# Two-layer attention and mixture kernel on 8 cores: order of TensorE's work at the start and in the first turns, and when the expert weights are split

## The chip, the cores and the metric

The kernel runs as one launch on the 8 cores of one Trainium2 chip, without any exchange between them: each core computes 128 rows of the output (one half of a sequence of 256 tokens; it computes the first layer for the whole sequence, since the second layer's keys need it). The metric is the device time of the slowest core in microseconds (us).

## The reference, cut to what matters

Two layers over x of shape 4 x 256 x 512, each of the form x + attention(norm(x)) * silu(mixture(norm(x))).

```python
xn = _layernorm(x)
s = attention(xn, wq, wk, wv, wo)            # 32 heads of 16, causal, rotary
sel = argmax(softmax(xn @ gate_w.T + gate_b))  # one of 8 experts for each token
g = silu(xn @ expert_w[sel].T + expert_b[sel]) # each expert 512 x 512
x = x + s * g
xn = _layernorm(x)
s = gqa_attention(xn, w_qkv, b_qkv, w_dense, b_dense)  # 32 query heads, 8 kv heads
g = silu(lora_mixture(xn))                   # top 2 of 4, rank 16
x = x + s * g
```

## The kernel before, in words

**Split operands.** Most matmuls run in float16 with each operand split in two, a high part and the rest (low part), and take three products (high by high, high by low, low by high) over 4 chunks of 128 rows, which makes 12 steps (STEPS) of 128 x 512. A weight comes from memory as float32 in pieces of 128 x 1024 elements (512 KB; a few are smaller). For each piece ScalarE writes the high part (line 547) and VectorE then the low part (line 754); both go through the pieces strictly in one order, each by its own calls split(up_to), which do all pieces below that number. Counted from 0: pieces 0 and 1 are the query weight (used as float32, never split), 2 the small router weights, 3 and 4 the key weight, 5 and 6 the value weight, 7 and 8 expert 0, 9 and 10 expert 1, and so on to 21 and 22 for expert 7; 23 and 24 the output weight w_o0, 25 the biases, 26 the second layer's key/value weight, 27 and 28 its query weight. The list split_by (before the helpers in build) holds the numbers 9 to 26, so that split(split_by[j]) does all pieces below 9 + j. SyncE issues the loads in the same order, 11 pieces ahead and then each when the piece that used its slot has its low part.

**Each engine has its own written-out program.** The lists start_pe, start_act, start_dve and start_pool name the jobs of the start; run0 (lines 516, 694, 1096 and 1569, one for each engine) is the first layer's loop; between_* and run1 are the later parts. Engines meet at semaphores alone, and each does its list in order.

**The start.** Tokens come in two tiles of 128. turn(0, t) transposes tile t of the normalised x on TensorE (line 1410); ScalarE copies it out twice (float32 times a scale, line 559, and the float16 high part, line 561), VectorE writes the low part (line 902). queries0 (two halves, 4 float32 matmuls each, line 1205) projects tile 0's queries, proj(0,1,0) tile 1's. proj(0,t,1) and proj(0,t,2) are keys and values (line 1194) and wait for the low parts of their weight pieces. After a query or key projection ScalarE multiplies with the rotary tables (lines 573, 574), VectorE adds (line 947, "rope"), then stack: ScalarE writes the high part (line 594), GpSimd the low part (line 502); again: VectorE copies the high part a second time (line 937). natural writes the untransposed x in two parts for the gather (lines 612 and 907). small and choose find each token's expert, ranks gives each token its slot in an order sorted by expert, and the matrix perm, of zeros and ones, does the sorting. keep_warm issues matmuls whose result nobody reads.

**The first layer's loop (run0).** There are 8 turns k, each for one group of 4 heads. In turn k TensorE turns the queries with their maxima (line 1227), computes the scores of group k+1 in three banks (line 1279 and others), turns queries and keys of group k+2, computes the transposed scores of group k (lines 1294 to 1309), then "unit" k: the 12 matmuls of expert k over the sorted tokens (line 1214), then the values of group k-1 (lines 1336 to 1340). ScalarE copies the turned queries (line 667, qmT), does one split, copies, takes the exponentials twice (line 678 in float16, line 686 in float32), and does a second split. GpSimd subtracts the two (line 513, "p_lo"). VectorE finds two of the maxima (line 1054), splits, finds the third, copies, splits, and adds unit k into the result (line 983), then scales the output of group k-1 (lines 1064, 1072). In odd turns from 3 on a chunk of attention outputs is transposed into the bank that the unit uses, and the unit waits for VectorE's low part of it (line 1087).

Pieces by turn before: ScalarE 8 and 9, later 10 and 11, in turn 0; then in turn k piece 2k+10 in its first split and 2k+11 in its second. VectorE 8 and 9 in turn 0, 10, 11 and 12 in turn 1, then 2k+9 in its first and 2k+10 in its second. Unit k needs piece 2k+8. In turn 7 TensorE first does out0(1), 9 of the 12 steps of the output projection of tile 1, which needs pieces 23 and 24, and only then unit 7, the values of group 6, unit 8 (the shared last one), the values of group 7 and the rest of the output projection:

```python
                    if k + 1 == GROUPS:
                        job(out0_bank(1), "out0", 1)
                    job(0, "expert", k)
```

```python
                elif kind == "out0":
                    t, = at
                    pe.wait_ge(s["w_lo"], halves(until["o0"]))
```

**Around turn 0.** Before the loop TensorE does half of proj(0,1,2), turns group 0, does sel and gather 0 and 1 (line 1470: the sorted tokens, high and low part, each copied out to xs, lines 602 and 917), two banks of scores of group 0, turns group 1, the third bank, and the other half of proj(0,1,2). In turn 0 the job chosen transposes perm and the choice of expert (lines 1481 and 1484) into the bank that proj(0,1,2) used, after the transposed scores and ahead of unit 0; ScalarE copies them out (lines 607, 608, permT and chosenT), which is needed only at the loop's end. GpSimd's first p_lo waits for these transposes, as it writes over perm.

## Time and profile before

| what | us |
|---|---|
| device time, three runs: median (lowest, highest) | 174.46 (174.28, 184.31) |
| the profiled execution's own time | 175.4 |
| its span, slowest core (core 5) | 172.9 |
| spans of the 8 cores | 171.3, 170.9, 171.2, 169.0, 171.0, 172.9, 170.9, 167.3 |
| busy in the span, core 5: TensorE matmul, VectorE, ScalarE, GpSimd | 135.8, 125.8, 107.2, 58.0 |

The profile is of one execution and shows core 5, the slowest; the other cores can be asked as well. Its span runs from the first to the last instruction; the time that is measured is 2.5 us longer (175.4 against 172.9). In a row of a timeline the columns are: start and duration in us, engine, line of the kernel, operation, what is written and what is read, count, and in brackets the idle time ahead of it with what ended it. PE is TensorE, DVE VectorE, ACT ScalarE, POOL GpSimd.

### The profile page before, as it was taken

To read this page: it belongs to the slowest core of one execution; us is meant where nothing else is said; L and a number is where in the kernel's file an instruction comes from. 1 tells how busy PE (TensorE), PEld (TensorE's weight loads), DVE (VectorE), ACT (ScalarE), POOL (GpSimd) and SP (SyncE) were. 2 spreads that over 40 slices of the span, in tenths; PEclk is the share of its full clock that TensorE was granted. 3 is DMA by queue.
4 is the path that set the end of the run, shared out by engine and by line. 5 is a ranking of instruction groups with operands and counts; after the bars stand their busy time and mean duration, and the time that the engine had idled before them with its cause. 6 is when DMAs were issued, how large, how long until landed. Compare 5 with 4: busy or idle time off the path is not lost.

```text
span 172.9 us, 3403 instructions; the slowest of 8 cores (167.3 to 172.9 us)
## 1 busy us (share of the span) xinstructions
PE 135.8 (79%) x1270; PEld 78.3 (45%) x1270; DVE 125.8 (73%) x252; ACT 107.2 (62%) x151; POOL 58.0 (34%) x59
## 2 busy tenths in 40 slices
PE   7599898995989959995984999958857848760960
PEld 2244343752547536572752355325644545540530
DVE  6737999896398895988686646999649455679533
ACT  3039837689898996999599334232497665981110
POOL 8500326200607246060633306012310845674000
PEclk9879899997899999999999699999999978997585
DMA  4899999200006626262343700000000000000001
GB/s 128 261 319 307 348 330 318 105 2 4 0 13 229 166 93 230 45 201 64 121 140 120 280 13 4 0 0 0 0 4 0 0 4 0 0 4 2 0 0 61
DMA packets 5199, 16.92 MB, mean 98 GB/s; under 512 B 704, under 2 KB 832, under 8 KB 5184
## 3 DMA queue, kind: packets, MB, share of 16 engines
q1 hardware_dynamic: 5184, 16.72, 30.3%
q8 instruction: 10, 0.16, 0.4%
q14 instruction: 5, 0.04, 0.1%
HBM read 16.45 MB, written 0.26 MB: 97 GB/s over the span
## 4 chain that ended last, share of the span: by engine, by line
PE 46%; DVE 28%; issue 11%; ACT 7%; POOL 3%; DMA 3%; SPq 0%; DVEq 0%; POOLq 0%; ACTq 0%
PE psBW L1214 14%; PE psS L1194 5%; DVE w_all L754 5%; DVE qs L1054 4%; DVE w_o L754 3%; DMA x<-in_x 3%; PE psO L1340 2%; PE psO L1338 2%; PE psO L1336 2%; PE psS L1279 2%; PE psT L1227 2%; DVE p L947 2%; PE psS L1205 2%; PE psT L1214 2%; PE psBW L1410 1%
## 5 line engine op out<-in xcount | busy, mean ns | idle before, releaser
L513 POOL TENSOR_TENSOR p_lo<-p,p_his 128x1536 f16<-128x1536 f32 (+1 forms) x7 | 18.8, 2684 | 33.2 <-ACT p L686 33.2
L1054 DVE TENSOR_REDUCE qs<-psS 128x2 f16<-128x512 f32 (+1 forms) x40 | 26.2, 690 | 3.0 <-PE psS L1279 1.8
L1214 PE MATMUL psBW<-w_all,xs 128*128 128x512 f16 x96 | 24.7, 412 | 4.3 <-DVE aT L1087 3.5
L754 DVE SCALAR_TENSOR_TENSOR w_all<-slots,w_all 128x1024 f16<-128x1024 f32 x15 | 21.0, 1400 | 0.2 <-ACT w_all L547 0.2
L678 ACT ACTIVATE p_his<-psBW 128x1536 f16<-128x1536 f32 (+1 forms) x14 | 17.8, 1269 | 4.0 <-PE psBW L1309 4.0
L686 ACT ACTIVATE p<-psBW 128x1536 f32<-128x1536 f32 (+1 forms) x16 | 19.9, 1241 | 0.2
L1194 PE MATMUL psS<-w_o,aT 128*128 128x512 f16 x36 | 12.1, 474 | 8.9 <-DVE w_o L754 7.6
L1214 PEld LDWEIGHTS psBW<-w_all,xs 128*128 (+1 forms) x96 | 9.8, 105 | 17.9 <-issue 9.5
L513 POOL TENSOR_TENSOR w_o<-p,p_his 128x1536 f16<-128x1536 f32 (+1 forms) x4 | 11.0, 2742 | 17.0 <-ACT p L686 17.0
L547 ACT ACTIVATE w_all<-slots 128x1024 f16<-128x1024 f32 x15 | 15.8, 1052 | 0.0
L983 DVE SCALAR_TENSOR_TENSOR ffn<-psBW,mine,ffn 128x512 f32 (+1 forms) x8 | 6.0, 751 | 13.4 <-PE psBW L1214 13.4
L1336 PE MATMUL psO<-vs,p_his 128*128 128x17 f16 x144 | 12.4, 172 | 0.1
L1336 PEld LDWEIGHTS psO<-vs,p_his 128*128 128x128 f16 x144 | 11.6, 97 | 1.7 <-issue 0.6
L1338 PE MATMUL psO<-vs,p_his 128*128 128x16 f16 x144 | 12.3, 171 | 0.0
L1338 PEld LDWEIGHTS psO<-vs,p_his 128*128 128x128 f16 x144 | 11.4, 97 | 1.3 <-issue 0.3
L667 ACT ACTIVATE qmT<-psT 128x512 f16<-128x512 f16 (+1 forms) x16 | 7.8, 490 | 5.9 <-PE psT L1227 5.8
L1064 DVE RECIPROCAL recip<-psO 128x8 f32<-128x8 f32 (+1 forms) x16 | 3.1, 194 | 9.5 <-PE psO L1340 9.5
L1227 PE MATMUL psT<-ident,qs 128*128 128x128 f16 x80 | 8.4, 219 | 1.6 <-ACT qmT L667 0.7
L1277 PE MATMUL psS<-mask_qk,identb 128*128 128x256 bf16 x32 | 9.0, 280 | 0.9 <-issue 0.8
L1194 PEld LDWEIGHTS psS<-w_o,aT 128*128 128x128 f16 x36 | 3.6, 110 | 13.0 <-DVE w_o L754 7.9
L502 POOL TENSOR_TENSOR qs<-p,qs 128x512 f16<-128x512 f32 (+1 forms) x4 | 3.9, 974 | 15.7 <-ACT qs L594 15.7
L1227 PEld LDWEIGHTS psT<-ident,qs 128*128 128x128 f16 x80 | 5.3, 98 | 6.7 <-ACT qmT L667 2.8
(249 smaller groups left out, 346.1 us busy)
## 6 DMA issues: line engine op xcount, KB each, us to landing
slots<-in_w_exp SPq DMA_DIRECT2D x12, 512.0 KB, 5.8
slots<-in_w_qkv SPq DMA_DIRECT2D x5, 512.0 KB, 8.1
slots<-in_w_o SPq DMA_DIRECT2D x4, 512.0 KB, 4.1
w_qkv<-in_w_exp SPq DMA_DIRECT2D x3, 512.0 KB, 13.5
slots<-in_w_q SPq DMA_DIRECT2D x2, 512.0 KB, 4.9
x<-in_x SPq DMA_DIRECT2D x2, 256.0 KB, 4.0
w_o<-in_w_qkv SPq DMA_DIRECT2D x1, 512.0 KB, 10.7
w_o<-in_w_exp SPq DMA_DIRECT2D x1, 512.0 KB, 11.5
```

The costliest lines, as they stand in the source:

```text
L513: pool.tensor_tensor(low_place(x)[:, 0:w], exact_place(x)[:, 0:w], high_place(x)[:, 0:w], ALU.subtract).then_inc(s["p_lo"], 1)
L547: act.activation(dst[:, 0], src, ACT.Copy, scale=WS).then_inc(s["w_hi"], 1)
L678: act.activation(high_place(x), src, ACT.Exp, scale=scale).then_inc(s["p_hi"], 1)
L686: act.activation(exact_place(x), src, ACT.Exp, scale=scale).then_inc(s["p32"], 1)
L754: dve.scalar_tensor_tensor(out=dst[:, 1], in0=src, scalar=WS, in1=dst[:, 0], op0=ALU.mult, op1=ALU.subtract).then_inc(s["w_lo"], 1)
L1054: dve.tensor_reduce(out, src, AX.X, ALU.max, negate=True).then_inc(s["s_max"], 1)
L1194: last_ = pe.matmul(out, lhs[:, i, c, at], w[:, j, c, lo:lo + out.shape[1]], start=start and (c, i, j) == steps[0], stop=(c, i, j) == step ...
L1214: last_ = pe.matmul(out, xs[i][c][:, at], w[:, j, c, :], start=(c, i, j) == steps[0], stop=(c, i, j) == steps[-1])
L1227: last = pe.transpose(tT[:, at:at + P], q[:, t, h:h + 2, :].rearrange("p h k -> p (h k)"), ident16[:])
L1277: pe.matmul(bank[:, :, P:SEQ], identb[:], mask_qk[:].unsqueeze(1).broadcast_to([P, 2, P]), start=True, stop=False, skip_group_check=True)
L1336: pe.matmul(o_ps[:, i, h, :], high_place(x)[:, at:at + P], vs[l][:, kt, v, 0:HD + 1], start=kt == 0, stop=False, skip_group_check=True)
L1338: pe.matmul(o_ps[:, i, h, 0:HD], high_place(x)[:, at:at + P], vs[l][:, kt, v, HD + 1:VW], start=False, stop=False, skip_group_check=True)
```

## The change

In words:

- **Start.** TensorE transposes the second tile ahead of the first tile's queries, with one keep_warm matmul in place of two. VectorE splits piece 4 ahead of natural. The second copies (again) of the keys, two of the four, go from VectorE to ScalarE: again(0,1) ahead of stack(0,1,1), again(1,1) ahead of the values' high part of tile 0. The semaphore they shared becomes two.
- **Ahead of the loop.** TensorE does 8 of the 12 steps of proj(0,1,2) first, in place of 6, and gather 1 after turning group 1, in place of before the scores of group 0.
- **Turn 0.** TensorE does unit 0 ahead of chosen. The two copies of chosen go from ScalarE to VectorE, behind its addition of unit 0.
- **Splits.** ScalarE: 8 and 9 in turn 0 and nothing behind its exponentials; 10, then 11 and 12 in turn 1; from turn 2 on piece 2k+9 in the first split and 2k+10 in the second. VectorE: 8 and 9 in turn 0, 10 alone in turn 1, 11 and 12 in turn 2's first split and 13 in its second, from turn 3 on 2k+8 in the first and 2k+9 in the second. What is left comes in the split up to kv1: for ScalarE pieces 25 and 26 behind turn 7, for VectorE 24, 25 and 26 in turn 7. TensorE's program has no other change, so out0(1) still waits for piece 24.

The diff, cut to its core (unchanged lines mostly left out):

```diff
@@ -301,13 +301,13 @@
-        start_pe = [("turn", 0, 0), ("keep_warm", 2), ("queries0", 0), ("turn", 0, 1), ("queries0", 1), ("proj", 0, 1, 0), ("small", 0), ("proj", 0, 0, 1),
+        start_pe = [("turn", 0, 0), ("keep_warm", 1), ("turn", 0, 1), ("queries0", 0), ("queries0", 1), ("proj", 0, 1, 0), ("small", 0), ("proj", 0, 0, 1),
                     ("proj", 0, 1, 1), ("ranks",), ("proj", 0, 0, 2)]
         start_act = [("turn", 0, 0), ("turn", 0, 1), ("weights", 4), ("natural",), ("proj", 0, 0, 0), ("weights", 5), ("stack", 0, 0, 0), ("proj", 0, 1, 0), ("weights", 7),
-                     ("stack", 0, 1, 0), ("proj", 0, 0, 1), ("stack", 0, 0, 1), ("proj", 0, 1, 1), ("stack", 0, 1, 1), ("proj", 0, 0, 2), ("weights", 8)]
-        start_dve = [("turn", 0, 0), ("flags",), ("turn", 0, 1), ("weights", 4), ("proj", 0, 0, 0), ("natural",), ("weights", 5), ("again", 0, 0), ("proj", 0, 1, 0),
+                     ("stack", 0, 1, 0), ("proj", 0, 0, 1), ("stack", 0, 0, 1), ("proj", 0, 1, 1), ("again", 0, 1), ("stack", 0, 1, 1), ("again", 1, 1), ("proj", 0, 0, 2), ("weights", 8)]
+        start_dve = [("turn", 0, 0), ("flags",), ("turn", 0, 1), ("weights", 4), ("proj", 0, 0, 0), ("weights", 5), ("natural",), ("again", 0, 0), ("proj", 0, 1, 0),
                      ("small", 0), ("choose", 0), ("weights", 6), ("proj", 0, 0, 1), ("weights", 7), ("again", 1, 0), ("proj", 0, 1, 1), ("ranks",),
-                     ("again", 0, 1), ("again", 1, 1), ("proj", 0, 0, 2), ("weights", 8)]
+                     ("proj", 0, 0, 2), ("weights", 8)]
@@ -324,7 +324,7 @@
-        OFF_PE = ("gates", "add", "weights", "choose", "split_y", "late_values")
+        OFF_PE = ("again", "gates", "add", "weights", "choose", "split_y", "late_values")
@@ -337,7 +337,7 @@
         START_BANK = {("queries0", 0): 2, ("queries0", 1): 2, ("turn", 0, 0): 0, ("turn", 0, 1): 1, ("proj", 0, 0, 0): 2, ("proj", 0, 1, 0): 4, ("small", 0): 3, ("proj", 0, 0, 1): 5, ("proj", 0, 1, 1): 6,
-                      ("ranks",): 2, ("proj", 0, 0, 2): 1, ("keep_warm", 2): 6}
+                      ("ranks",): 2, ("proj", 0, 0, 2): 1, ("keep_warm", 1): 6}
@@ -595,17 +595,20 @@
                         act.activation(dst[..., j * HD:(j + 1) * HD], stacked(l, part, lo, hi), ACT.Copy).then_inc(s["qk_again1"], 1)
+                elif kind == "again":
+                    t, part = at
+                    m = number0(t, part)
+                    dst = stacks(0, t, part)
+                    act.wait_ge(s["qk_hi0"], m + 1)
+                    act.activation(dst[..., HD:2 * HD], dst[..., 0:HD], ACT.Copy).then_inc(s["k_again0"], 1)
                 elif kind == "gather" and at[0] == 0:
                     last.then_inc(s["xs_hi"], 1)
-                elif kind == "chosen":
-
-                    act.wait_ge(s["chosen_T"], 1)
-                    act.activation(permT[:], half[:, 0:TILES * SEQ].rearrange("p (t n) -> p t n", t=TILES), ACT.Copy, scale=XS * WS).then_inc(s["permT"], 1)
-                    act.activation(chosenT[:], half[0:EXPERTS, TILES * SEQ:(TILES + 1) * SEQ], ACT.Copy, scale=XS).then_inc(s["chosenT"], 1)
                 elif kind == "natural":
@@ -698,7 +701,7 @@
                     with_maxima(these[k])
-                    split(split_by[2 * k + 2 - (k == 0)])
+                    split(split_by[max(2 * k + 1 - (k == 1), 1)])
                     if k + 2 < GROUPS:
@@ -707,9 +710,8 @@
                     softmax(these[k], 1)
-                    if k == 0:
-                        job(6, "chosen")
-                    split(split_by[2 * k + 3])
+                    if k:
+                        split(split_by[2 * k + 2])
                 split(until["kv1"])
@@ -910,6 +912,12 @@
                     shares(ps)
+                elif kind == "chosen":
+                    half = ps.bitcast(F16)
+                    dve.wait_ge(s["chosen_T"], 1)
+                    dve.tensor_scalar(permT[:], half[:, 0:TILES * SEQ].rearrange("p (t n) -> p t n", t=TILES), XS * WS, None, ALU.mult).then_inc(s["permT"], 1)
+                    dve.tensor_scalar(chosenT[:], half[0:EXPERTS, TILES * SEQ:(TILES + 1) * SEQ], XS, None, ALU.mult).then_inc(s["chosenT"], 1)
                 elif kind == "gather" and at[0] == 1:
@@ -931,10 +939,10 @@
                     m = number0(t, part)
-                    dst, j = stacks(0, t, part), 1 if part == 1 else 2
+                    dst = stacks(0, t, part)
                     dve.wait_ge(s["qk_hi0"], m + 1)
-                    dve.tensor_copy(dst[..., j * HD:(j + 1) * HD], dst[..., 0:HD]).then_inc(s["qk_again0"], 1)
+                    dve.tensor_copy(dst[..., 2 * HD:3 * HD], dst[..., 0:HD]).then_inc(s["q_again0"], 1)
                 elif kind == "gates":
@@ -1107,7 +1115,7 @@
                         chunk_lo(these[k - 2])
-                    split(split_by[2 * k + (k > 0)])
+                    split(split_by[2 * k])
                     if k + 1 < GROUPS:
@@ -1116,10 +1124,12 @@
                         job(6, "proj", 0, 1, 2)
-                    split(split_by[2 * k + 2 - (k == 0)])
+                    split(split_by[2 * k + 1 - (k == 1)])
                     if k + 1 == GROUPS:
                     job(0, "expert", k)
+                    if k == 0:
+                        job(6, "chosen")
                     if k:
@@ -1232,7 +1242,8 @@
                     pe.wait_ge(s["qk_lo0"], 2 * TILES)
-                    pe.wait_ge(s["qk_again0"], 2 * TILES)
+                    pe.wait_ge(s["q_again0"], TILES)
+                    pe.wait_ge(s["k_again0"], TILES)
                     pe.wait_ge(s["cleared0"], 1)
@@ -1423,12 +1434,12 @@
                             for at_lo, at_hi, late_ in ((0, STEPS // 2, 1), (STEPS // 2, STEPS, 0)):
-                                if lo <= at_lo and at_hi <= hi:
+                                if lo < at_hi and at_lo < hi:
                                         pe.wait_ge(s["xt_lo0"], t + 1)
-                                    last_ = product(ps, xT, t, w_all[:, part], 0, part=(at_lo, at_hi))
+                                    last_ = product(ps, xT, t, w_all[:, part], 0, part=(max(lo, at_lo), min(hi, at_hi)))
                         else:
@@ -1568,17 +1579,17 @@
-                job(6, "proj", 0, 1, 2, hi=STEPS // 2)
+                job(6, "proj", 0, 1, 2, hi=STEPS - 4)
                 turn_qk(these[0])
                 job(3, "gather", 0)
-                job(5, "gather", 1)
                 pe.wait_ge(s["first"], 1)
                 turn_qk(these[1])
+                job(5, "gather", 1)
                 scores(these[0], 2, 3)
-                job(6, "proj", 0, 1, 2, lo=STEPS // 2)
+                job(6, "proj", 0, 1, 2, lo=STEPS - 4)
                 for k in range(GROUPS):
@@ -1595,11 +1606,11 @@
                         scores(these[k + 1], 2, 3)
-                    if k == 0:
-                        job(6, "chosen")
                     if k + 1 == GROUPS:
                     job(0, "expert", k)
+                    if k == 0:
+                        job(6, "chosen")
                     if k:
                 job(7, "expert", EXPERTS)
```

## Rows read from the trace of the kernel before

**Rows 1.** The cores, with span and mean granted clock.

```profile
core 0: 171.3 us, clock 0.928
...
core 5: 172.9 us, clock 0.919
...
core 7: 167.3 us, clock 0.947
```

**Rows 2.** The page, part 4, the chain that ended last, by engine.

```profile
PE 46%; DVE 28%; issue 11%; ACT 7%; POOL 3%; DMA 3%; SPq 0%; DVEq 0%; POOLq 0%; ACTq 0%
```

**Rows 3.** Timeline of TensorE, core 5: units 3, 4 and 6.

```profile
64.91 2.76 PE L1214 MATMUL psBW<-w_all,xs 128*128 128x512 f16 x12 [1.78 <-DVE aT L1087]
...
71.36 2.75 PE L1214 MATMUL psBW<-w_all,xs 128*128 128x512 f16 x12
...
86.32 2.75 PE L1214 MATMUL psBW<-w_all,xs 128*128 128x512 f16 x12
```

**Rows 4.** Timeline of TensorE, core 5, turns 0 and 1.

```profile
40.83 0.40 PE L1481 MATMUL psO<-ident,p_lo 128*128 128x128 f16 x4 [1.77 <-DVE vs L883]
...
41.36 4.45 PE L1214 MATMUL psBW<-w_all,xs 128*128 128x512 f16 x12
...
49.50 2.76 PE L1214 MATMUL psBW<-w_all,xs 128*128 128x512 f16 x12 [0.73 <-DVE w_all L754]
```

**Rows 5.** Timeline of VectorE, core 5, turn 7.

```profile
92.45 2.35 DVE L754 SCALAR_TENSOR_TENSOR w_o<-slots,w_o 128x1024 f16<-128x1024 f32 x2
95.65 1.72 DVE L754 SCALAR_TENSOR_TENSOR bias<-slots,bias 128x512 f16<-128x512 f32 x1 [0.85 <-ACT bias L547]
```

**Rows 6.** Timeline of TensorE, core 5, turn 7.

```profile
94.86 2.90 PE L1194 MATMUL psS<-w_o,aT 128*128 128x512 f16 x9 [2.59 <-DVE w_o L754]
97.55 3.70 PE L1214 MATMUL psBW<-w_all,xs 128*128 128x512 f16 x12
```

**Rows 7.** Timeline of TensorE, core 5, start: second half of the queries.

```profile
12.06 1.88 PE L1205 MATMUL psS<-slots,p_his 128*128 128x512 f32 x4
```

**Rows 8.** Timeline of VectorE, core 5, start: piece 4, then two second copies.

```profile
18.17 2.18 DVE L754 SCALAR_TENSOR_TENSOR w_all<-slots,w_all 128x1024 f16<-128x1024 f32 x1
...
28.52 1.46 DVE L937 COPY ks<-ks 128x512 f16<-128x512 f16 x2
```

**Rows 9.** Timeline of ScalarE, core 0, start: piece 3.

```profile
13.01 1.06 ACT L547 ACTIVATE w_all<-slots 128x1024 f16<-128x1024 f32 x1 [0.37 <-DMA slots<-in_w_qkv]
```

**Rows 10.** Timeline of ScalarE, core 5, start: high part of the values.

```profile
28.37 0.61 ACT L578 ACTIVATE vs<-psS 128x512 f16<-128x512 f32 x1
```

**Rows 11.** Timeline of VectorE, core 5: pieces in turns 4, 5, 6.

```profile
70.47 1.22 DVE L754 SCALAR_TENSOR_TENSOR w_all<-slots,w_all 128x1024 f16<-128x1024 f32 x1
...
76.93 2.12 DVE L754 SCALAR_TENSOR_TENSOR w_all<-slots,w_all 128x1024 f16<-128x1024 f32 x1
...
85.88 1.22 DVE L754 SCALAR_TENSOR_TENSOR w_all<-slots,w_all 128x1024 f16<-128x1024 f32 x1
```

**Rows 12.** Timeline of GpSimd, core 5, p_lo of turn 4.

```profile
74.86 3.10 POOL L513 TENSOR_TENSOR p_lo<-p,p_his 128x1536 f16<-128x1536 f32 x1 [5.29 <-ACT p L686]
```

**Rows 13.** Timeline of ScalarE, core 5, turn 7.

```profile
90.75 1.05 ACT L547 ACTIVATE w_o<-slots 128x1024 f16<-128x1024 f32 x1
...
93.65 1.45 ACT L686 ACTIVATE p<-psBW 128x1536 f32<-128x1536 f32 x1
94.98 0.63 ACT L547 ACTIVATE bias<-slots 128x512 f16<-128x512 f32 x1
```

**Rows 14.** Timeline of GpSimd, core 5, turn 7.

```profile
95.17 1.64 POOL L513 TENSOR_TENSOR w_o<-p,p_his 128x768 f16<-128x768 f32 x1 [3.00 <-ACT p L686]
```

**Rows 15.** Windows, cores 0 and 7: busy by engine, then granted clock (PEclk).

```profile
core 0: us, PE busy (x) PEld busy (x) DVE busy (x) ACT busy (x) POOL busy (x), PEclk, DMA share, GB/s
94.50:98.00 3.50, 3.50 (x11) 1.15 (x10) 2.40 (x2) 0.46 (x1) 0.72 (x1) 0.54 0.88 300
...
94.50:98.00 3.50, 3.50 (x49) 2.08 (x48) 2.13 (x3) 0.00 (x0) 0.00 (x0) 1.00 0.72 212
```

## What the change should do to the time: the prediction, made before the run

> **What bounds the kernel now.** I read the cores first: seven spans lie between 167.3 and 171.3 us, and core 5 alone needs 172.9 [rows 1]. The time measured with this profile is 175.4, so 2.5 us lie around the span. Then the chain of waits: no single engine holds it. TensorE has 46% of it, VectorE 28% [rows 2], so what an edit is worth has to be read turn by turn. In the timelines two places matter most. The first is turn 0: TensorE stands 1.77 us until the values' low part has left the bank that the transposes want; only then come the transposes and unit 0, and unit 0 takes 4.45 us on this core where unit 4 takes 2.75 [rows 3, 4]. The second is turn 7: TensorE has been idle for some 2.6 us when out0(1) starts at 94.86, right behind VectorE's w_o pieces (23 and 24), which end at 92.45 + 2.35 = 94.80 [rows 5, 6]. Behind it TensorE has work without a gap to the gates of the first layer, so what is late there is late at the end.
>
> **Start.** Tile 1's transposes wait for x alone, and that is there in time. Today the first half of the queries stands in front, and the second half starts at 12.06 and ends at 13.94 [rows 7]; the eight matmuls then run in one stretch and end within 0.2 us of that, so TensorE itself gains nothing. ScalarE gets tile 1 some 2.7 us earlier and can do the router weights, piece 3 (as soon as it lands) and natural before the queries are done. Its rotary multiplication then starts behind the queries (14.2), some 1.2 us earlier than now. Piece 4's low part, now 18.17 to 20.35 behind natural [rows 8], comes at 17.3: 16.05 when ScalarE has its high part, plus 1.2. natural takes the place beside GpSimd's subtraction, so VectorE is through with both 0.9 us earlier on core 5. On core 0 ScalarE waits for the landing of piece 3 until 13.01 [rows 9]; there all ScalarE times stay, and piece 4, now ahead of natural, waits 0.2 us for its high part: a loss of 0.2. VectorE is dense from there to about 30, so this shift (between -0.9 and +0.2) is carried on. keep_warm's missing matmul costs nothing, as transposes stand in its place.
>
> **Second copies.** VectorE loses two copies of 1.46 us together [rows 8]. ScalarE gains two; the nearest row is the cast of as many elements for the values, 0.61 us [rows 10]. The first lies in a gap of ScalarE. The second stands in front of the values' high part and piece 7, and these move by 0.6; VectorE waits for both. VectorE therefore reaches its copy of the turned keys of group 0 no earlier than by the start's shift. I put the gain at 0 (bounds: 1.4 gained, 0.6 lost; the value sits near the lower one since VectorE's next two jobs both wait for ScalarE).
>
> **Gather 1 later.** Scores of group 0 can start at VectorE's key copy, as now. But gather 1 (1 us of matmuls) now stands ahead of the third bank, so the third maximum comes 0.6 us later, and VectorE's copies of gather 1 behind it too. With the start's shift that is 0 on core 5 and 0.6 to 0.8 late on core 0.
>
> **Turn 0 and 1.** Unit 0 no longer waits for the values but for piece 8, whose low part is done at 39.3 on core 5; with about 0.5 us from a low part to the unit (unit 1 now starts so: the row with 0.73 of idle time, [rows 4]) it starts at 39.8 in place of 41.36. The wait ahead of it is 1.1 in place of 1.77, and I take it that the clock stays up, so it lasts 2.75, not 4.45. Transposes, the turned queries and ScalarE's copy of them follow at once, since ScalarE has two pieces and two copies less in between. What is late next is piece 10: VectorE adds unit 0 until 43.3, does chosen's copies (0.9; bounds 0.4 and 1.4, from key copies of 0.41 with half the partitions and four PSUM casts of 1.40), two maxima (1.3), and piece 10 (1.2), until 46.6. Unit 1 starts at 47.0 in place of 49.50: -2.5 on core 5. On core 0 the clock is up today at unit 0 (its unit 0 lasts 2.76), and the start gives nothing: of the 2.5 only 0.2 are left.
>
> **Turns 2 and 3.** In turn 2 VectorE has two pieces (11, 12) between its maxima, and unit 2 needs the second. From unit 1's start: unit and values 3.1, addition and scaling 1.3, maxima 1.3, pieces 2.35, then 0.2 to 0.5 to the unit: 8.1 where it is 6.5 now. So unit 2 loses 1.6. Turn 3 gives 0.9 back: VectorE's piece now takes 2.12 as GpSimd's p_lo runs beside it (the twin in turn 5: 76.93 with 2.12 beside 74.86 with 3.10 [rows 11, 12]), and p_lo hangs on the scores, not on the unit, so it is over by then. At unit 3 core 5 is 1.7 early, core 0 is 0.3 late.
>
> **Turns 4 to 6.** Unit k needs piece 2k+8, and VectorE now does that between the maxima of the same turn. Now unit 4 starts at 71.36, while VectorE's piece in that place runs from 70.47 to 71.69 [rows 3, 11]; with the lag the unit starts at 72.0, 0.65 later. In odd turns the unit waits for the chunk behind that piece anyway, so nothing is added, and the 0.65 of turn 4 goes into the p_lo stall of turn 5, whose end stays. Turn 6 has the same delay, 1.1 (86.32 against 87.1 and the lag), but turn 7 has no such stall: scores and exponentials follow by the same.
>
> **Turn 7, the term that decides.** Now ScalarE does piece 24 at 90.75, ahead of both exponentials, and the piece behind them is the bias at 94.98 [rows 13]. One later in each turn makes 23 the piece in front and 24 the one behind. out0(1) needs 24. ScalarE is through with it at 94.98 + 1.05 = 96.03; GpSimd's last p_lo runs from 95.17 to 96.81 [rows 14], and the bias shows what VectorE does beside it: it starts at 95.65 and ends 0.57 behind GpSimd, 1.72 in place of some 0.68 [rows 5]. Piece 24 would end at 96.75 + 1.2 = 97.95, and out0(1) start at 98.0 in place of 94.86: 3.15 lost (without the stall 2.4), and 1.1 from turn 6 on top.
>
> The Trainium skill (SBUF — State Buffer, Who interferes with whom) says the pair of ports that VectorE and GpSimd share is held for a whole instruction, by whichever came first. By that VectorE would block p_lo, not be blocked, wherever ScalarE's piece were ready first; here p_lo starts 0.9 ahead, so the sum is that with the stall.
>
> The wait ahead of out0(1) grows from 2.6 to about 5.7. The clock granted on core 0 from 94.5 to 98 is 0.54, so mostly at 1.2 GHz, and 1.00 on core 7 [rows 15]. The loss is in the present time: 21 matmuls of out0(1) and unit 7 take 2.90 and 3.70 [rows 6], some 1.6 more than at 2.4 GHz throughout. I take it as unchanged; bounds are 1.6 gained and 2.7 lost (all 21 at twice the warm spacing; 12 in 2.75 make that 0.216).
>
> The Trainium skill (TensorE: Matmul & The Clock Gate, What's actually happening) calls the throttled clock the default that only activity lifts; by it the longer wait makes a slow start here certain and a longer slow stretch likely: the last rival below.
>
> **Sum.** Core 5: -1.7 + 1.1 + 3.15 = +2.6, a span of 175.5. Core 0: +0.3 + 1.1 + 3.15 = +4.6, a span of 175.9. Four more cores have spans like core 0's. With 2.5 around the span: 178.4 us, 3.0 over the profiled execution's 175.4 and 3.9 over the median of 174.46, or 2.3%. Within 2% is about what a measurement of this kernel can tell from no change; that bound lies at 177.95.
>
> **Rivals.**
> 1. *The front gains more, the loss at turn 7 stays.* VectorE's 1.46 come through whole, and every core gains 2.5 to 3 by unit 3. For it: VectorE is dense from 20 to 30 us. Against: ScalarE's copy stands ahead of the jobs it waits for. 178.4 - 2.8 = 175.6. Chance 0.22.
> 2. *Faster.* The stall of VectorE beside p_lo is the one mechanism: the pieces' shift frees not only turn 3 but turns 5 and 7, since VectorE meets p_lo after it is over. Each gives 0.9, and in turn 7 the stall of 0.75 goes; with core 5's 2.5 of turn 0 kept that is -1.7 - 1.8 - 0.75 + 4.25 = 0 against the median; it turns faster once the exponentials in turn 6 come as early as now (1.1 more) and the clock stays up at out0(1) (1.6): 171.8. It decides where more than 4.2 come in ahead of turn 7. Against it: p_lo in turns 4 and 6 hangs on the same scores as the maxima. Chance 0.05.
> 3. *Clock.* out0(1) and unit 7 run at 1.2 GHz throughout: 8.9 in place of 6.2 to 6.6 from start to end, 2.4 more: 180.8. For it: the wait is more than twice as long. Against: the clock comes back after a few us of work in every stretch of the trace. Chance 0.18.
>
> **How the numbers follow.** The forecast, 178.4, has 0.55, with its own range from 177.0 to 179.8 (the bounds of chosen's copies, the lag, and which core is last). The range to hold 8 in 10 reaches into both rivals, 175.4 to 180.8. Slower by over 2%: two thirds of the forecast's and all of the clock's, 0.57; within 2%: the rest of the forecast's and rival 1, 0.40; faster by over 2%: 0.03.
>
> **What would show it.** ScalarE's piece 24 behind the float32 exponential of turn 7, and out0(1) starting 1.9 to 3 us behind that piece's start with an idle time of 5 us or more that ends at VectorE's w_o; unit 0 released by VectorE's w_all, with 2.75 us on all cores; unit 2 waiting about 1.5 us for w_all; units 4 and 6 released by w_all. I am wrong if out0(1) starts by 96, or if unit 3 starts before 62 on most cores.

## The result, and the profile after

The changed kernel takes 191.74 us (189.68 to 191.93) beside 174.37 us (174.21 to 184.31) for the kernel before: a ratio of 1.1003, 95% interval 1.0971 to 1.1035. (Ratios, here and below, leave out executions in which one die was held back against the other, which does not make the rest free of low clocks; medians and ranges leave out none.) Forecast were 178.4 us and a range up to 180.8. The profiled execution of after took 189.68 us. These are its cores (span and mean granted clock, as in [rows 1]):

```profile
core 0: 178.8 us, clock 0.909
...
core 2: 177.7 us, clock 0.928
...
core 5: 179.5 us, clock 0.919
core 6: 188.0 us, clock 0.777
core 7: 187.4 us, clock 0.788
```

Two things happened, and this view already parts them. Six cores lie between 177.5 and 179.5 us at mean clocks of 0.91 to 0.93 (before had 0.92 to 0.95); that is mainly the schedule. Two lie some 9 us above them at a lower clock, and those two set the time. The page shows core 6; its row of the granted clock, in 40 slices (9 is 0.9 or more), and the chain that answers to [rows 2]:

```profile
PEclk9998888888888888888887578888876886585575
...
PE 54%; DVE 21%; ACT 9%; issue 7%; DMA 5%; SPq 1%; POOL 1%; DVEq 0%; ACTq 0%; POOLq 0%
```

From the fourth slice on the clock never rises above 8 again, and TensorE's share of the chain has gone from 46% to 54%.

**The schedule, on a core at full clock.** Timeline of TensorE, core 2 of after: units 0 to 4 and 6, out0(1), unit 7 (they answer to [rows 3, 4, 6]):

```profile
39.31 2.75 PE L1224 MATMUL psBW<-w_all,xs 128*128 128x512 f16 x12 [0.54 <-issue]
...
47.39 2.76 PE L1224 MATMUL psBW<-w_all,xs 128*128 128x512 f16 x12 [1.84 <-DVE w_all L756]
...
55.75 2.76 PE L1224 MATMUL psBW<-w_all,xs 128*128 128x512 f16 x12 [1.74 <-DVE w_all L756]
...
63.99 2.76 PE L1224 MATMUL psBW<-w_all,xs 128*128 128x512 f16 x12 [1.39 <-DVE aT L1095]
...
71.31 2.76 PE L1224 MATMUL psBW<-w_all,xs 128*128 128x512 f16 x12 [0.70 <-DVE w_all L756]
...
86.82 2.76 PE L1224 MATMUL psBW<-w_all,xs 128*128 128x512 f16 x12 [1.09 <-DVE w_all L756]
...
98.45 4.02 PE L1204 MATMUL psS<-w_o,aT 128*128 128x512 f16 x9 [5.68 <-DVE w_o L756]
102.27 3.72 PE L1224 MATMUL psBW<-w_all,xs 128*128 128x512 f16 x12
```

Core 0 of before, which is no slower than most, has for units 3 and 6, out0(1) and unit 7:

```profile
63.32 2.76 PE L1214 MATMUL psBW<-w_all,xs 128*128 128x512 f16 x12 [1.79 <-DVE aT L1087]
...
84.73 2.75 PE L1214 MATMUL psBW<-w_all,xs 128*128 128x512 f16 x12
...
93.26 3.01 PE L1194 MATMUL psS<-w_o,aT 128*128 128x512 f16 x9 [2.58 <-DVE w_o L754]
96.06 3.59 PE L1214 MATMUL psBW<-w_all,xs 128*128 128x512 f16 x12
```

So core 2 is 0.7 late at unit 3, 2.1 at unit 6 and 5.2 at out0(1), and the idle time there has grown from 2.6 to 5.68, ended by VectorE's w_o. VectorE, core 2: pieces 10, 18 (turn 5) and 24, to be read beside [rows 5, 11]:

```profile
44.50 2.33 DVE L756 SCALAR_TENSOR_TENSOR w_all<-w_qkv,w_all 128x1024 f16<-128x1024 f32 x1
...
76.89 1.25 DVE L756 SCALAR_TENSOR_TENSOR w_all<-slots,w_all 128x1024 f16<-128x1024 f32 x1
...
96.58 1.82 DVE L756 SCALAR_TENSOR_TENSOR w_o<-slots,w_o 128x1024 f16<-128x1024 f32 x1 [1.28 <-ACT w_o L547]
```

ScalarE and GpSimd of the same core, turn 7 (as [rows 13, 14]):

```profile
94.15 1.44 ACT L689 ACTIVATE p<-psBW 128x1536 f32<-128x1536 f32 x1
95.48 1.06 ACT L547 ACTIVATE w_o<-slots 128x1024 f16<-128x1024 f32 x1
```

```profile
95.68 1.64 POOL L513 TENSOR_TENSOR w_o<-p,p_his 128x768 f16<-128x768 f32 x1 [4.27 <-ACT p L689]
```

ScalarE does piece 24 behind the float32 exponential. VectorE waits for it 1.28 us and then needs 1.82, beside GpSimd's p_lo, which runs from 95.68 to 97.32: VectorE starts 0.9 us behind p_lo and ends 1.1 us behind its end. That is the chain the prediction drew.

**The clock.** Windows of core 6, the slowest, and then of core 2 (PEclk is the third column from the end):

```profile
10.00:12.00 2.00, 2.00 (x6) 0.94 (x5) 1.57 (x8) 0.87 (x3) 0.00 (x0) 1.00 0.99 311
12.00:14.00 2.00, 2.00 (x5) 0.83 (x5) 0.42 (x1) 1.51 (x2) 0.00 (x0) 0.91 1.01 322
14.00:16.00 2.00, 2.00 (x5) 0.89 (x4) 1.53 (x2) 2.00 (x4) 0.00 (x0) 0.81 1.02 358
...
20.00:94.00 74.00, 66.50 (x563) 38.31 (x562) 54.39 (x102) 55.01 (x70) 23.77 (x11) 0.81 0.36 118
```

```profile
10.00:12.00 2.00, 2.00 (x4) 0.74 (x3) 1.78 (x9) 1.16 (x3) 0.00 (x0) 0.50 1.05 336
12.00:14.00 2.00, 2.00 (x6) 0.95 (x5) 0.34 (x1) 1.43 (x2) 0.00 (x0) 0.99 0.98 336
```

On core 6 the clock falls to 0.81 at about 13 us and is 0.81 over all of 20 to 94 us. That is neither 1.2 nor 2.4 GHz. A unit takes 3.32 us there instead of 2.76:

```profile
66.80 3.32 PE L1224 MATMUL psBW<-w_all,xs 128*128 128x512 f16 x12 [1.39 <-DVE aT L1095]
```

Core 2 had been at 0.50 from 9 to 12 us, and its clock went up to 1.00 instead. In five executions of after, 28 of 40 cores ran at a mean clock under 0.85; the others were at 0.90 or more. No execution was without such cores, and they came in pairs (0 and 1, 2 and 3, and so on). Median spans: 177.6 at full clock, 187.1 at the low one. ("At full clock" means a mean of 0.90 or more. Such cores too have stretches at 1.2 GHz: from unit 8 to the end they take 70.8 to 73.2 us in this execution, and 69.5 to 71.0 in before's. So differences of 1 us between these medians say little.)

### The profile page after: what moved, and what is told of

The parts are those of the page before. It is cut to its first block, busy times and chain, and to the rows that moved or that the text cites. A ratio compares the mean times of both kernels' runs of the same rounds, so it can differ in the third digit from the quotient of the medians.

```text
span 188.0 us, 3401 instructions; the slowest of 8 cores (177.5 to 188.0 us)
## 1 busy us (share of the span) xinstructions
PE 151.9 (81%) x1269; PEld 85.2 (45%) x1269; DVE 124.8 (66%) x252; ACT 108.0 (57%) x151; POOL 58.2 (31%) x59
## 4 chain that ended last, share of the span: by engine, by line
PE 54%; DVE 21%; ACT 9%; issue 7%; DMA 5%; SPq 1%; POOL 1%; DVEq 0%; ACTq 0%; POOLq 0%
PE psBW L1224 14%; PE psS L1204 6%; DVE w_all L756 5%; DMA slots<-in_w_qkv 5%; PE psS L1290 3%; DVE w_o L756 3%; PE psO L1204 2%; PE psT L1237 2%; DVE qs L1062 2%; PE psO L1351 2%; PE psO L1349 2%; ACT p_his L681 2%; PE psBW L1320 2%; PE psBW L1316 2%; PE psBW L1312 2%
## 5 line engine op out<-in xcount | busy, mean ns | idle before, releaser
L1224 PE MATMUL psBW<-w_all,xs 128*128 128x512 f16 x96 | 26.8, 439 | 6.9 <-DVE w_all L756 3.6
L1204 PE MATMUL psS<-w_o,aT 128*128 128x512 f16 x36 | 13.7, 527 | 11.8 <-DVE w_o L756 10.6
L756 DVE SCALAR_TENSOR_TENSOR w_all<-slots,w_all 128x1024 f16<-128x1024 f32 x15 | 18.1, 1215 | 2.1 <-ACT w_all L547 2.1
L1288 PE MATMUL psS<-mask_qk,identb 128*128 128x256 bf16 x32 | 10.1, 316 | 0.5 <-issue 0.5
L1237 PE MATMUL psT<-ident,qs 128*128 128x128 f16 x80 | 9.6, 241 | 0.3 <-DVE aT L1095 0.2
L1237 PEld LDWEIGHTS psT<-ident,qs 128*128 128x128 f16 x80 | 6.3, 106 | 4.9 <-issue 2.6
```

The source lines that it names most:

```text
L756: dve.scalar_tensor_tensor(out=dst[:, 1], in0=src, scalar=WS, in1=dst[:, 0], op0=ALU.mult, op1=ALU.subtract).then_inc(s["w_lo"], 1)
L1204: last_ = pe.matmul(out, lhs[:, i, c, at], w[:, j, c, lo:lo + out.shape[1]], start=start and (c, i, j) == steps[0], stop=(c, i, j) == step ...
L1224: last_ = pe.matmul(out, xs[i][c][:, at], w[:, j, c, :], start=(c, i, j) == steps[0], stop=(c, i, j) == steps[-1])
L1237: last = pe.transpose(tT[:, at:at + P], q[:, t, h:h + 2, :].rearrange("p h k -> p (h k)"), ident16[:])
L1288: pe.matmul(bank[:, :, P:SEQ], identb[:], mask_qk[:].unsqueeze(1).broadcast_to([P, 2, P]), start=True, stop=False, skip_group_check=True)
```

## The experiments

Before, beside the experiments, is not as steady as in the first comparison, where one of four executions took 184.31 us: it has low cores in 19 of 25 executions. So each run is read by two numbers: the median span of its cores at full clock (0.90 or more), which is the schedule, and how many of its cores had a mean clock under 0.85, each core of each execution counted. The runs were on three chips.

| kernel | chip | time, us | spans at full clock | cores under 0.85 |
|---|---|---|---|---|
| before, beside e1 to e4 | A | 181.18 (174.32 to 184.00) | 170.6 | 10 of 56 |
| before, beside e5 to e8 | B | 183.31 (173.32 to 185.89) | 170.3 | 8 of 56 |
| before, beside e9 to e11 | C | 184.64 (182.35 to 186.15) | 170.7 | 48 of 88 |
| e1, splits alone | A | 182.76 | 178.1 | 2 of 32 |
| e2, start alone | A | 184.46 | 171.2 | 18 of 32 |
| e3, turn 0 alone | A | 182.97 | 170.9 | 12 of 32 |
| e4, all but the splits | A | 184.47 | 171.5 | 36 of 48 |
| e5, TensorE's start order alone | B | 184.47 | 170.7 | 28 of 48 |
| e6, all but that order | B | 182.55 | 178.6 | 2 of 32 |
| e7, piece 24 early on ScalarE | B | 189.04 | 177.0 | 26 of 48 |
| e8, after, started cold | B | 186.25 | 177.9 | 6 of 32 |
| e9, e6 with turn 7 mended | C | 185.19 | 174.5 | 12 of 40 |
| e10, e5 started cold | C | 174.27 | 170.6 | 3 of 48 |
| e11, before started cold | C | 178.60 | 171.2 | 12 of 64 |

**e1: the kernel before with the new split schedule only.**

```diff
-                    split(split_by[2 * k + 2 - (k == 0)])
+                    split(split_by[max(2 * k + 1 - (k == 1), 1)])
...
-                    split(split_by[2 * k + 3])
+                    if k:
+                        split(split_by[2 * k + 2])
...
-                    split(split_by[2 * k + (k > 0)])
+                    split(split_by[2 * k])
...
-                    split(split_by[2 * k + 2 - (k == 0)])
+                    split(split_by[2 * k + 1 - (k == 1)])
```

> The kernel before with the changed splits of both engines (the pieces one later in each turn) and nothing else. Theory S (the schedule costs at turn 7, as the prediction's sum has it): out0(1) waits for piece 24 behind the exponentials; cores with the full clock have spans 4 to 6 us over those before (175 to 177), and the time is 178 to 180. Theory C (the clock is another matter and comes from the start or turn 0): granted clocks over the execution stay near 0.92, as before, on nearly all cores of nearly all executions. Rival to C (the long wait or the moved pieces bring the low clock): mean clocks of 0.78 on some cores in most executions, and a time of 187 or more.

Measured: ratio 1.0394 (1.0124 to 1.0664), too wide an interval to call it slower by over 2%. Spans at full clock are 178.1 where before has 170.6: the splits alone cost 7.5 us, more than the 4 to 6 expected and as much as the whole change does at full clock (177.6). Three of four executions have no core under 0.85.

**e2: the start only** (the new lists of the start, the second copies on ScalarE, piece 4 ahead of natural).

```diff
-        start_pe = [("turn", 0, 0), ("keep_warm", 2), ("queries0", 0), ("turn", 0, 1), ("queries0", 1),
+        start_pe = [("turn", 0, 0), ("keep_warm", 1), ("turn", 0, 1), ("queries0", 0), ("queries0", 1),
...
-("natural",), ("weights", 5), ("again", 0, 0)
+("weights", 5), ("natural",), ("again", 0, 0)
...
-                     ("again", 0, 1), ("again", 1, 1), ("proj", 0, 0, 2), ("weights", 8)]
+                     ("proj", 0, 0, 2), ("weights", 8)]
```

> The kernel before with the three edits of the start alone: second tile's transposes ahead of the queries with one keep_warm matmul, VectorE's piece 4 ahead of natural, and the keys' second copies on ScalarE. By the prediction's sum it gains 0 to 0.9 us. Theory C1 (TensorE's work at the start without a gap keeps the clock at 0.81 on some cores to the end): mean clock 0.78 on some cores in most executions and a time of 182 to 187. Rival C2 (turn 0 does it, since its wait ahead of unit 0 shrinks from 1.8 to 0.5 us): clocks as before and 173.5 to 174.5.

Measured: spans at full clock 171.2, so the start brings nothing. But 18 of 32 cores are under 0.85, and no execution is without, where before beside it has 10 of 56 and three of seven executions without. This points to the start for the price of the clock.

**e3: turn 0 only** (unit 0 ahead of chosen, chosen's copies on VectorE, 8 and 4 steps of the values, gather 1 later).

```diff
-                    if k == 0:
-                        job(6, "chosen")
...
                     job(0, "expert", k)
+                    if k == 0:
+                        job(6, "chosen")
```

> The kernel before with 8 and 4 steps of proj(0,1,2), gather 1 later, unit 0 ahead of chosen and chosen's copies on VectorE, and nothing else. By the prediction's sum unit 0 starts 1.3 to 1.6 us earlier and the time falls by 0.5 to 1.5. Theory C1: clocks as before, 173 to 174. Rival C2: mean clock 0.78 on some cores in most executions and over 182.

Measured: spans at full clock 170.9, no gain and no loss, where 0.5 to 1.5 us of gain were expected. One of its four executions took 174.4 with every core at full clock. The others had 12 low cores between them, more by share than before's 10 of 56, in a kernel whose first 20 us are those of before. So a share from four executions is a rough number, and e3 does not clear turn 0 of a part in it.

**e4: the changed kernel with the old split schedule** (e1's diff undone in it).

> The changed kernel with the splits of before. Theory S: the wait ahead of out0(1) is back at 2.6 us, and cores with the full clock have spans of 169 to 171, 7 us less than with the change. If the clock comes from the start or turn 0, some cores stay at 0.78 and the time is 179 to 183, some 9 below the changed kernel; if it comes from the late pieces, all clocks are near 0.92 and the time is 172 to 174.

Measured: spans at full clock 171.5, low cores 36 of 48, in every execution, and 184.47 us, 7.3 below the changed kernel. Take the splits away and 6 us of schedule go, while the clock stays low. With e1, this parts the two prices.

**e5: the kernel before with TensorE's start order only.**

```diff
-        start_pe = [("turn", 0, 0), ("keep_warm", 2), ("queries0", 0), ("turn", 0, 1), ("queries0", 1),
+        start_pe = [("turn", 0, 0), ("keep_warm", 1), ("turn", 0, 1), ("queries0", 0), ("queries0", 1),
```

> The kernel before with TensorE's start order alone: the second tile's transposes ahead of all eight float32 query matmuls of tile 0, one keep_warm matmul in place of two. Theory C1 (16 float32 matmuls of 512 columns in one stretch from 9 us on, on both cores of a pair at the full clock, bring the granted clock to 0.81, and it stays there): mean clocks of 0.78 on at least one pair of cores in nearly every execution, and a time of 182 to 185. Rival C3 (the copies on ScalarE or VectorE's order do it): clocks as in the kernel before beside it, a time within 1% of that.

**e6: the changed kernel without that order** (the same diff the other way round).

> The changed kernel with TensorE's start order of before, all else as changed. Theory C1: the share of cores at a mean clock of 0.78 falls from three quarters to that of the kernel before (about one in five), and the fastest execution is one with all cores at the full clock, spans 176 to 179.5, time 179.5 to 182. Rival C3: three quarters of the cores stay at 0.78 and every execution is at 189 or more.

Measured: e5 has 28 low cores of 48 and no execution without; e6 has 2 of 32, and three of four executions without, on the same chip; e6's ratio is 1.0484 (1.0381 to 1.0586). By its time e5 can't be told from before beside it (184.47 against 183.31), since four of before's seven executions had low cores too; what parts them is how many cores fall. Over chips A and B together, the kernels with the new order and 12 warming matmuls (e2, e4, e5, e7) have no execution of 20 without low cores; those with the old order (before, e1, e3, e6) have 13 of 26. So one reordered list makes the low clock much more frequent there. On chip C before itself has low cores in all its 11 executions, and the new order was not run there with 12 warming matmuls. What the list changes for TensorE is that the 16 float32 matmuls of queries and tile 1's queries now stand in one stretch; before, four float32 transposes stood between the first four and the rest. It also has one keep_warm matmul less, and no run parts the two. TensorE of core 6 of e5, and its pair's other core, 7, by windows:

```profile
9.01 3.60 PE L1205 MATMUL psS<-slots,p_his 128*128 128x512 f32 x8
12.45 4.26 PE L1205 MATMUL psBW<-slots,p_his 128*128 128x512 f32 x8
```

```profile
10.00:12.00 2.00, 2.00 (x6) 0.81 (x5) 1.72 (x9) 0.74 (x2) 0.00 (x0) 1.00 0.99 338
12.00:14.00 2.00, 2.00 (x6) 0.90 (x5) 0.72 (x1) 1.81 (x2) 0.00 (x0) 0.88 1.01 311
```

Core 1 of the same execution, whose pair (0 and 1) kept the full clock:

```profile
10.00:12.00 2.00, 2.00 (x4) 0.78 (x3) 1.71 (x9) 1.00 (x3) 0.00 (x0) 0.50 1.04 313
12.00:14.00 2.00, 2.00 (x6) 0.93 (x5) 0.17 (x1) 1.26 (x2) 0.00 (x0) 0.98 0.96 332
```

The profiles of the five kernels with the new order and the old warming (after, e2, e4, e5, e7) hold 20 pairs. In 11 both cores stood at 1.00 from 8 to 12 us, and all 11 fell to 0.81 at about 13 us. In 9 one core or both stood at 0.50 for a part of that time, and none fell. This does not carry over to the old order. In before's profile all four pairs fell, between 15 and 18 us, two of them with a core at 0.50 earlier; in those of e1, e3, e6 and e9, which come from executions without low cores, 15 of 16 pairs stood at 1.00 from 8 to 12 us and none fell. So both cores at 1.00 there is not enough by itself.

The Trainium skill (TensorE: Matmul & The Clock Gate, Seeing it yourself) describes a peak-current limit of 13/16 of the clock, 0.8125, which takes a whole die once three of its cores run dense matmuls and holds while the load lasts. The level agrees with the 0.81 here, and so does that it stays for the rest of the kernel in after; in before's profile it went again by 33 us, with TensorE at work. The unit does not agree: in after cores 6 and 7 are at 0.81 over all of 20 to 94 us beside core 4 of the same die at 1.00.

**e7: the changed kernel, with ScalarE's first split in turn 7 doing 23 and 24.**

```diff
-                    split(split_by[max(2 * k + 1 - (k == 1), 1)])
+                    split(split_by[max(2 * k + 1 - (k == 1), 1) + (k + 1 == GROUPS)])
```

> The changed kernel, in which ScalarE does piece 24 ahead of the exponentials of turn 7 (with 23), as before the change. Theory S: out0(1) waits only for VectorE's pieces 22, 23, 24 behind the chunk and starts 2.0 us earlier than with the change; with the shorter wait less of out0(1) and unit 7 runs at 1.2 GHz; cores at the full clock have spans of 174 to 175.5 in place of 177.6. The cores at 0.81 keep that clock, with spans of 184 to 186, and the time is 186 to 188. Rival (the delay at turn 7 is not on the path to the end): spans of 177 or more.

Measured: ratio 1.0875 (1.0723 to 1.1027); spans at full clock 177.0, only 0.6 below after where 2.1 to 3.6 were expected, and at the edge of what the rival gives. VectorE of core 0, turn 7, and what TensorE waited for:

```profile
93.86 0.42 DVE L1095 SCALAR_TENSOR_TENSOR aT<-psBW,aT 128x256 f16<-128x256 f32 x1 [2.43 <-ACT aT L695]
94.20 1.22 DVE L756 SCALAR_TENSOR_TENSOR w_all<-slots,w_all 128x1024 f16<-128x1024 f32 x1
95.33 2.35 DVE L756 SCALAR_TENSOR_TENSOR w_o<-slots,w_o 128x1024 f16<-128x1024 f32 x2
```

```profile
97.75 3.79 PE L1204 MATMUL psS<-w_o,aT 128*128 128x512 f16 x9 [4.67 <-DVE w_o L756]
```

The stall beside p_lo is gone (two pieces in 2.35), but VectorE now stands 2.43 us ahead of the chunk of attention outputs, for ScalarE does two pieces ahead of its half of that chunk. Behind it come three pieces, 22, 23 and 24, in a row; before had two. out0(1) starts 10.6 us behind unit 6 (11.6 in after, 8.5 in before). Piece 24's place on ScalarE was one of two obstacles; VectorE's own backlog was the other.

**e8: the changed kernel with 2 warming matmuls at the beginning in place of 12.**

```diff
-            keep_warm(psO[:], 12)
+            keep_warm(psO[:], 2)
```

> The changed kernel with 2 in place of 12 keep_warm matmuls at the very start, so that TensorE is at 1.2 GHz when the float32 matmuls begin. In the profiles so far a pair of cores fell to 0.81 near 13 us only where both of its cores were at the full clock from 8 to 12 us. Theory C1: no core stays at 0.81, mean clocks are 0.90 to 0.93 everywhere, the start loses 1 to 2.5 us, and the time is 180 to 183, some 8 below the changed kernel. Rival (the low clock has nothing to do with what TensorE does at the start): clocks of 0.78 as with the change and a time of 190 or more.

Measured: low cores 6 of 32 where after has 28 of 40 and e7 on the same chip 26 of 48, and two of four executions (179.95 and 181.48) without any. These two are what the changed kernel takes, with this start, when the clock stays up. The other two took 191.01 and 191.46, so neither the theory (no core stays at 0.81) nor its rival came true in full.

**e9: e6 with turn 7 mended on both engines.** ScalarE does 22 and 23 at the end of turn 6, 24 first in turn 7; VectorE does 22 ahead of the chunk.

```diff
-                    split(split_by[max(2 * k + 1 - (k == 1), 1)])
+                    split(split_by[max(2 * k + 1 - (k == 1), 1) + (k + 1 == GROUPS)])
...
-                        split(split_by[2 * k + 2])
+                        split(split_by[2 * k + 2 + (k + 2 == GROUPS)])
...
                     else:
+                        split(split_by[2 * k])
                         chunk_lo(these[k - 2])
-                    split(split_by[2 * k])
+                    split(split_by[2 * k + (k + 1 == GROUPS)])
```

> The changed kernel without its new start order, so compare it with e6_order_undone (spans of cores at full clock 178.6). ScalarE does piece 23 at the end of turn 6, where it stood idle for 1.5 us, and piece 24 first in turn 7; VectorE does piece 22 ahead of its chunk of attention outputs in turn 7, and 23 and 24 behind it. Theory (turn 7 holds most of the splits' price): VectorE's w_o pieces end near 95.5 and out0(1) starts at about 95.7 in place of 98.5; spans of cores at full clock fall by 2.5 to 3.5, to 175.1 to 176.1. Rival (the splits' price lies ahead, in turns 1 to 6, or the layer's end does not follow out0(1)): out0(1) earlier by no more than 1, or spans within 1 us of 178.6.

Measured: spans at full clock 174.5 in place of e6's 178.6 (on another chip; before has 170.7 there and 170.3 beside e6). VectorE and TensorE of core 0, turn 7:

```profile
90.53 1.50 DVE L756 SCALAR_TENSOR_TENSOR w_all<-slots,w_all 128x1024 f16<-128x1024 f32 x1
92.09 0.42 DVE L1095 SCALAR_TENSOR_TENSOR aT<-psBW,aT 128x256 f16<-128x256 f32 x1
92.44 2.35 DVE L756 SCALAR_TENSOR_TENSOR w_o<-slots,w_o 128x1024 f16<-128x1024 f32 x2
```

```profile
94.84 2.12 PE L1205 MATMUL psS<-w_o,aT 128*128 128x512 f16 x9 [2.58 <-DVE w_o L756]
```

out0(1) again starts 8.5 us behind unit 6, as in before, with the old idle time of 2.58, and so on all eight cores. (Core 0 is the quickest of them, 171.0 us, as its out0(1) kept the full clock.) Mending turn 7 gave 4.1 us: 3.1 is the shorter wait, and from out0(1) to unit 8 the cores of e9 take 6.7 us in the mean where those of e6 take 7.4. The rest of the splits' 7.5 us is not mended by it. A part lies ahead of turn 7: core 2 of e9 has unit 6 at 87.04 where core 2 of before has 84.51. The ratio of 0.9758 (0.9585 to 0.9932) is to a kernel before that had low cores in all its 11 executions on this chip, and is no gain of the schedule.

**e10: e5 with 2 warming matmuls.** The diffs of e5 and e8 together.

> The kernel before with the new start order and 2 warming matmuls in place of 12. Theory (a clock of 0.81 comes to a pair of cores when both run the float32 matmuls of 9 to 16 us at the full clock; slow transposes and first matmuls put that off): of the core-executions with a mean clock below 0.85 there are far fewer than the 28 of 48 that the start order alone had, 12 or fewer of 48 and some executions with none; spans of cores at full clock 170.5 to 172.5. Rival (the low clock hangs on the order or the adjacency of the two stretches of float32 matmuls and not on the clock they run at): again 20 or more of 48, and no execution without.

**e11: the kernel before with 2 warming matmuls.** The diff of e8.

> The kernel before with 2 warming matmuls in place of 12 and nothing else. Theory (as for e10): fewer core-executions below 0.85 than the 18 of 112 of the kernel before, so that most of its executions take 173.5 to 176 where half of the kernel before's take 181 to 186 beside it; spans at full clock 170.3 to 172 (the transposes and first matmuls cost up to 1 us more, ahead of waits for weights that hide most of it). Rival (the low clock of the kernel before comes by another way than the start's matmuls): the same share, about half of the executions at 181 and more.

Measured: e10 takes 174.27 us (173.14 to 183.71), ratio 0.9457 (0.9355 to 0.9559), with 3 low cores of 48 (and 3 more at 0.85 to 0.87) against 48 of 88 for before beside it; e11 178.60 us, ratio 0.9533 (0.9411 to 0.9654), 12 of 64. TensorE of core 2 of e10, and then of e11:

```profile
7.11 1.09 PE L1410 MATMUL psBW<-ident,xn 128*128 128x128 f32 x4 [4.95 <-DVE xn L772]
...
9.42 3.91 PE L1205 MATMUL psS<-slots,p_his 128*128 128x512 f32 x8
13.16 3.60 PE L1205 MATMUL psBW<-slots,p_his 128*128 128x512 f32 x8
```

```profile
8.88 3.78 PE L1205 MATMUL psS<-slots,p_his 128*128 128x512 f32 x4
```

The four transposes take 1.09 us where after has 0.63 for the same four. In e11 the first four float32 matmuls are slow (3.78; warm 1.88, [rows 7]). In e10 only a part of the first eight is: they take 3.91 us on core 2 and 4.2 to 5.3 on the others, where core 6 of e5 has 3.60. What the theory forecast for e10 came: the order stays and most of the low clock goes, where e5 had 28 of 48 on chip B. That the slower matmuls are the reason is argued, not shown, as a start with 2 warming matmuls also changes how much TensorE did in the 6 us ahead of them. For e11 the answer is mixed. Beside before on the same chip it falls less, but half its executions still took 181 to 183, with low cores at a mean of 0.83 to 0.84 and not 0.78, as if they fell later or for less time; no profile shows one. So float32 work at the full clock at 9 to 13 us is at most one way into the low clock and not the only one. The other was not found.

## Why the prediction was wrong

- **The step that failed** is the one on the clock: "I take it as unchanged", with 1.2 GHz in turn 7 as the only other level considered. The low clock makes 9.5 us (187.1 against 177.6), more than half of the 17.4 between the medians, and none of the rivals held it. TensorE's new order at the start, to which the runs on chips A and B trace it, stands in the sum at 0. That the gap is as wide as 17.4 is in part chance: in the first comparison only one of before's four executions was over 175 us, while on the three chips of the experiments its own median is 181 to 185, with low cores. The trace of before had it in plain sight. Windows of its core 0:

```profile
12.00:16.00 4.00, 4.00 (x11) 1.69 (x10) 2.50 (x4) 3.63 (x7) 0.00 (x0) 1.00 1.00 340
18.00:22.00 4.00, 2.48 (x11) 0.94 (x10) 3.75 (x12) 2.84 (x4) 1.31 (x2) 0.81 0.99 337
24.00:32.00 8.00, 8.00 (x57) 4.51 (x56) 7.77 (x20) 5.26 (x10) 2.89 (x2) 0.81 0.90 310
36.00:40.00 4.00, 2.64 (x26) 1.67 (x23) 4.00 (x9) 4.00 (x6) 0.00 (x0) 1.00 0.01 2
```

  A third level came 1 to 2 us behind the float32 matmuls and went by 33 us. The prediction moved just those matmuls together and said of it only that "TensorE itself gains nothing". Against its rival 3 it said that "the clock comes back after a few us of work in every stretch of the trace"; here it stayed down for some 15 us of work. The runs show that the new order makes the level frequent; how it does that stays open.
- **Turn 7** was right in mechanism and size: unit 6 to out0(1) takes 11.6 in place of 8.5, so 3.1 where 3.15 was forecast; e9 shows by undoing it that this is the cause. What it adds behind was taken as 0. Behind the longer wait out0(1) starts at 0.50 on all eight cores, where two of before's kept 1.00. On core 2, with 0.50 from 98 to 102 us and 0.72 from 102 to 106, out0(1) and unit 7 cost 1.1 more than on core 0 of before, half of rival 3's 2.4; on cores 0 and 4 of after they cost nothing more. (The bounds there took 0.216 us for a warm matmul; the 12 in 2.75 us that it names make 0.229.)
- **Turns 1 to 6** cost more than summed: unit 3 is 0.7 late in place of 0.3 (the prediction's own terms for core 0, -0.2 + 1.6 - 0.9, make 0.5, and turn 3 gave back 0.7, not 0.9), and 1.4 come in turns 4 to 6 in place of 1.1. The releases are the forecast ones at units 1, 2, 4 and 6 (w_all), and turn 5's piece takes 1.25, with no stall; unit 0 has no such release in the profile (0.54, issue). Together core 2 has 177.7 where core 0's forecast was 175.9.
- **Turn 0 on core 5** was to gain 2.5 by unit 1 and gained 1.7, from 49.50 to 47.83. Piece 10 was put at 1.2 us and took 2.33, as it now runs beside p_lo. The wait became 2.00, and the low clock that the edit was to remove from unit 0 came to unit 1 (timeline of TensorE, core 5 of after, beside [rows 4]):

```profile
47.83 4.45 PE L1224 MATMUL psBW<-w_all,xs 128*128 128x512 f16 x12 [2.00 <-DVE w_all L756]
```

  So core 5 is 1.2 late at unit 3 (66.12 against 64.91) where 1.7 early was forecast, and its span is 179.5 where 175.5 was. Without the low clock the kernel takes 179.95 and 181.48 (e8, which starts cold), inside the range and just over its top; the schedule alone was undersized by 1.6 to 3.1 us.
- **The start, the second copies and gather 1** are worth nothing measurable (e2 and e3: 171.2 and 170.9 where before has 170.6); for the second copies and gather 1 that is what was put on them. In the chances, two thirds of 0.55 and the 0.18 make 0.55 for slower, not 0.57. Rival 1, a front that gains more, did not come about.

## What to carry to other kernels

Read the row of the granted clock for every level that it takes and not for the one that you know, and price a reordering of TensorE's densest stretch by what that level costs over the whole kernel; here an execution with low cores takes some 10 us longer, and one job moved ahead of another made such executions the rule on two chips. When a piece of work is moved one place later everywhere, look for the last turn, where nothing catches up, and count the backlog on each engine that the piece passes through: mending one of the two gave 0.6 us, mending both 4.1. Where executions differ in their clock, compare spans of cores at the same clock; the medians of e1 and before on chip A differ by 1.6 us and hide a loss of 7.5.

## What was not expected of the hardware

- 0.81 comes to cores by pairs and stays: core 6 of after has 0.81 over all of 20 to 94 us, and has it again behind the idle 5.68 us of turn 7, which bring 0.50 for some 7 us. In the same 20 to 94 us the six cores of the other pairs run at 1.00, but for one dip of core 5. In before's profiled execution the same level came to all cores at 15 to 18 us and left one die at about 22 and the other at about 33.
- A cold start can be worth more than a warm one: with 2 warming matmuls in place of 12 (and the new order) the spans at full clock are the same (170.6 for e10, 170.7 for before), and 174.27 against 184.64 us was measured; with the old order (e11) 178.60. This is a gain in how often the clock falls; before's executions that kept the clock took 173.3 to 175.9 as well.
- The granted clock reads 1.00 while the first transposes of e10 take 1.09 us, where after has 0.63. At the start the row can't be trusted alone; the spacing of matmuls has to be read beside it.
- The share of low cores of one and the same kernel before went from 10 of 56 to 48 of 88 between chips, so shares are compared within one chip here. What puts a pair at 0.50 at 9 to 12 us in one execution and not in the next stays open.
